# Block attention on image patches: one 2 MB load per unit in place of two 1 MB loads, with x and out laid out by unit

**Profile.** How to read it: one execution, slowest core, us unless ns; L and a number is a source line. 1 busy time by engine, 2 the same in 40 slices (tenths; PEclk the granted TensorE clock), 3 DMA queues, 4 the chain that set the end, 5 groups by cost and what they waited for, 6 DMA issues and landing times.

```text
span 210.3 us, 4551 instructions; the slowest of 8 cores (206.1 to 210.3 us)
## 1 busy us (share of the span) xinstructions
PE 187.2 (89%) x1703; PEld 75.9 (36%) x1703; DVE 129.6 (62%) x176; ACT 90.3 (43%) x206; POOL 1.8 (1%) x10
## 2 busy tenths in 40 slices
PE   6298999999999999999999999999999999976930
PEld 1023433425243434343433425252444343431500
DVE  0003066859577676767676859686776756675590
ACT  2035736362725444453636272635354555722000
POOL 3000000000000000000000000000000000000000
PEclk9759999999999999999999999999999999998896
DMA  5999999999999999999999999999999999997367
GB/s 165 238 312 322 342 340 347 334 348 325 408 293 209 305 330 302 255 372 289 292 375 307 330 333 325 299 335 364 270 376 324 412 368 333 368 365 317 144 288 297
DMA packets 9525, 66.57 MB, mean 316 GB/s; under 512 B 1184, under 2 KB 1312, under 8 KB 5408
## 3 DMA queue, kind: packets, MB, share of 16 engines
q1 hardware_dynamic: 9504, 66.28, 94.0%
HBM read 33.25 MB, written 33.03 MB: 315 GB/s over the span
## 4 chain that ended last, share of the span: by engine, by line
PE 77%; DVE 7%; issue 7%; DMA 4%; ACT 1%; DVEq 1%; SPq 0%; ACTq 0%
PE PS L334 39%; PE PS L374 16%; PE PS L360 10%; PE PS L346 9%; DMA par<-params 4%; DVE OF L274 4%; DVE X L283 3%; PE PS L352 2%; DVEq L43 1%; PE PS L319 1%; ACT QKG L203 1%; ACT QKG L205 0%; ACT QKG L208 0%; ACT E L221 0%; SPq L150 0%
## 5 line engine op out<-in xcount | busy, mean ns | idle before, releaser
L334 PE MATMUL PS<-X,par 128*32 128x512 f32 (+1 forms) x768 | 93.9, 608 | 4.4 <-DMA par<-params 4.1
L283 DVE SCALAR_TENSOR_TENSOR X<-PS,par,X 128x1024 f32<-128x1024 f32 (+1 forms) x64 | 78.1, 1261 | 28.5 <-PE PS L374 28.3
L208 ACT ACTIVATE QKG<-PS,par 128x512 f32<-128x512 f32 (+1 forms) x84 | 55.8, 680 | 66.9 <-PE PS L334 65.7
L334 PEld LDWEIGHTS PS<-X,par 128*32 128x32 f32 x768 | 20.8, 111 | 54.5 <-issue 52.8
L374 PE MATMUL PS<-OF,par 32*128 32x512 f32 (+1 forms) x256 | 37.4, 643 | 2.6 <-DVE X L283 2.1
L360 PE MATMUL PS<-GT,PT 128*128 128x256 f32 x128 | 31.8, 391 | 0.0
L269 DVE STREAM_TRANSPOSE GT<-QKG 128x1024 f32<-128x1024 f32 x16 | 19.3, 1205 | 17.6 <-ACT QKG L208 17.6
L360 PEld LDWEIGHTS PS<-GT,PT 128*128 128x128 f32 x128 | 23.2, 191 | 14.0 <-issue 11.5
L274 DVE STREAM_TRANSPOSE OF<-PS 128x1024 f32<-128x1024 f32 x16 | 19.9, 1241 | 7.7 <-PE PS L360 7.7
L346 PEld LDWEIGHTS PS<-QKG 128*64 128x64 f32 x512 | 16.7, 138 | 19.7 <-issue 19.7
L346 PE MATMUL PS<-QKG 128*64 128x64 f32 x512 | 18.4, 224 | 5.9 <-DVE OF L274 2.7
(11 more groups left out here) (14 smaller groups left out, 15.2 us busy)
## 6 DMA issues: line engine op xcount, KB each, us to landing
X<-x SPq DMA_DIRECT2D x16, 1024.0 KB, 20.0
out<-X SPq DMA_DIRECT2D x16, 1024.0 KB, 23.2
X<-x SPq DMA_DIRECT2D x16, 992.0 KB, 22.8
out<-X SPq DMA_DIRECT2D x16, 992.0 KB, 22.6
par<-params SPq DMA_DIRECT2D x1, 160.0 KB, 10.6
par<-params SPq DMA_DIRECT2D x1, 51.5 KB, 7.5
```

The costliest lines, as they stand in the source:

```text
L208: nc.scalar.activation(kept, made.rearrange("p (c t) -> p c t", c=PARTCOLS), ACT.Identity, bias=bias[:, kind:kind + 1]).then_inc(qkg_kept, 1)
L283: nc.vector.scalar_tensor_tensor(out=place, in0=PS[:, bank:bank + 2, 0:row_size(u)], scalar=bias[:, OUT_BIAS:OUT_BIAS + 1], in1=place, op0 ...
L334: mm = nc.tensor.matmul(PS[quarter(r), proj_bank(u, j), 0:row_size(u)], W[:, kind, :], slot_rows(u, h, r, 1), start=True, stop=True)
```

**Old kernel.**

| what | value |
|---|---|
| time, median of 3 runs | 212.69 us (211.96 to 214.14) |
| span of the profiled execution, slowest core | 210.3 us (the cores: 206.1 to 210.3) |
| PE busy | 187.2 us, 89% of the span |
| DVE busy | 129.6 us, 62% |
| ACT busy | 90.3 us, 43% |
| chain that ended last, on PE | 77% of the span |
| packets of the hardware queue | 9504, 66.28 MB, 94.0% of 16 engines' span |
| mean DMA rate | 316 GB/s |
| out<-X, issue to landing (median) | 23.2 us (1024 KB), 22.6 us (992 KB) |

**Task.**

```python
y = jnp.einsum('oc,bchw->bohw', w_ptg, x) + b_ptg[None, :, None, None]   # 64 -> 48 channels
y = jnp.pad(y, ...)                      # 504x504 to 512x512
y = pixel_unshuffle(y, LBS)              # LBS = 8
yg = pixel_unshuffle(y, BS)              # BS = 4: blocks of 16 tokens
...
sa = jax.nn.softmax(jnp.einsum('bik,bjk->bij', qn, qt), axis=2)
o = jnp.einsum('bij,bjc->bic', sa, g)
...                                      # both shuffles back, cut to 504x504
out = jnp.einsum('oc,bchw->bohw', w_out, o) + b_out[None, :, None, None]
return out + x
```

**Change tried.** In DRAM a unit's two halves lie side by side in each partition's run (16 KB in a 128-token unit), where before the two halves were two blocks one behind the other. Unit 0 is still loaded by halves, each on a semaphore of its own. Every other unit is loaded by one transfer on one semaphore per slot. Stores are still by halves; each now writes 8 KB runs at a stride of 16 KB. A reload of a slot waits for both of its stores before it is issued; before, each half waited for its own.

```diff
-        x_loaded = [[sem(f"x_loaded_{s}_{h}") for h in range(HALVES)] for s in range(SLOTS)]
+        first_loaded = [sem(f"first_loaded_{h}") for h in range(HALVES)]
+        x_loaded = [sem(f"x_loaded_{s}") for s in range(SLOTS)]
...
+        def loads(u):
+            return times(u) - (16 if u % SLOTS == 0 else 0)
...
         def dram_part(t, u, h):
             n, g = divmod(u, GROUPS)
-            first = 128 * (g * HALVES * part_size(0) + h * part_size(u))
-            return t[n, first:first + 128 * part_size(u)].rearrange("(p f) -> p f", p=128)
+            first = 128 * g * HALVES * part_size(0)
+            unit = t[n, first:first + 128 * HALVES * part_size(u)].rearrange("(p f) -> p f", p=128)
+            return unit if h is None else unit[:, h * part_size(u):(h + 1) * part_size(u)]
 
         def slot_part(u, h):
+            if h is None:
+                return X[:, u % SLOTS, 0:HALVES * part_size(u)]
             return X[:, u % SLOTS, h * part_size(u):(h + 1) * part_size(u)]
...
-            def load(u, h):
-                sp.dma_start(slot_part(u, h), dram_part(x, u, h)).then_inc(x_loaded[u % SLOTS][h], 16)
+            def load_first(h):
+                sp.dma_start(slot_part(0, h), dram_part(x, 0, h)).then_inc(first_loaded[h], 16)
+
+            def load(u):
+                sp.dma_start(slot_part(u, None), dram_part(x, u, None)).then_inc(x_loaded[u % SLOTS], 16)
...
             for u in range(1, SLOTS):
-                for h in range(HALVES):
-                    load(u, h)
+                load(u)
...
                 ahead = u + SLOTS - 1
-                for h in range(HALVES):
-                    if SLOTS <= ahead < UNITS:
-
+                if SLOTS <= ahead < UNITS:
+                    for h in range(HALVES):
                         sp.wait_ge(out_stored[ahead % SLOTS][h], times(ahead - SLOTS))
-                        load(ahead, h)
+                    load(ahead)
...
                     if kind == Q:
-                        pe.wait_ge(x_loaded[u % SLOTS][h], times(u))
+                        if u == 0:
+                            pe.wait_ge(first_loaded[h], 16)
+                        elif h == 0:
+                            pe.wait_ge(x_loaded[u % SLOTS], loads(u))
...
-    return pixels[:, :, :, :, :, t_range].transpose(1, 6, 0, 3, 4, 7, 5, 2)
+    return pixels[:, :, :, :, :, t_range].transpose(1, 0, 3, 6, 4, 7, 5, 2)
```

More of the change, by code:

```diff
@@ L156, in _ @@
             rest = slice(at["bias"].stop, params.shape[1])
-            load(0, 0)
+            load_first(0)
             sp.dma_start(par[:, first], params[:, first]).then_inc(w_loaded, 16)
-            load(0, 1)
+            load_first(1)
             sp.dma_start(par[:, rest], params[:, rest]).then_inc(rest_loaded, 16)
             for u in range(1, SLOTS):
-                for h in range(HALVES):
-                    load(u, h)
+                load(u)
             for u in range(UNITS):
```

**Outcome.** Run time went up by 0.55%.

The changed kernel took 214.52 us (median of 20 runs, 212.96 to 218.0), the kernel before 213.08 us in the same series (20 runs, 211.96 to 214.51). The ratio is 1.0055, 95% interval 1.0031 to 1.0079: slower by about 1.2 us (213.08 x 0.0055). The ratios here compare runs in which no die ran at a disturbed clock.

What follows compares the result with a forecast made beforehand. The prediction took TensorE to bound the kernel where the change acts. It added 0.4 us of new wait for unit 1 to 212.7 us, giving 213.1 us, with a range of 210.9 to 215.6 us.

Steps and rivals of the forecast that it cites:

- TensorE bounds the kernel, so a faster load of x has nothing to take away: Whole span: TensorE is busy for 89% and waits only for the parameters' transfer, 4.1 us at the start.
- Unit 1 is the tight place: Unit 1's first projection, at 19.55 us, now needs both halves, landing near 15.9 and 19.3 us; 0 to 1 us new wait.
- 0.4 us for that wait: Likeliest new wait before unit 1's first projection, out of 0 to 1 us; added to the time before.
- The slack of 0.2 us: Time to spare between unit 1's second half landing near 19.3 us and its first projection at 19.55 us.
- The late reloads cost nothing: Unit 15, the last reload: slack before its first projection falls from about 6 to 4 us, at no cost.
- The stores at the end as before: End of the kernel: the stores are as many and as large as before.
- The strongest way to a slower time: Unit 1 lands 2 to 3 us late on the slowest core, a late reload uses up its 4 us: 215.7 us.

**Why the prediction held, and where its size was off.**

**Main cause.** The kernel is slower by 0.55% (0.31 to 0.79%), about 1.2 us, because TensorE now needs all 1984 KB of unit 1 before the unit's first projection. With nothing changed in the kernel before but a wait for both halves, the ratio was 1.0058 (1.0019 to 1.0098). With the change kept and only unit 1 loaded by halves again, it was 0.9978 (0.9948 to 1.0009). On one chip these two intervals don't meet. In three kernels that needed unit 1 whole, two of them on that chip and one on another, the average core's span rose by 1.4 to 1.7 us; with unit 1 by halves it did not rise (208.19 us, against 208.53).

**TensorE bounds the kernel, so a faster load of x has nothing to take away: right as far as it was put to the test.** In the kernel before, TensorE waited for no load of x on any of the 8 cores. What a faster load would do is not shown, for the loads did not become faster. The layout alone gave 0.9988 (0.9954 to 1.0021). Fewer, longer packets (7344 instead of 9504) left the rate at 312 GB/s against 315. The Trainium skill, "DMA: Bandwidth & Descriptors", Rules for kernel authors, asks for 128 partitions and at least 1 MiB in a transfer for the full bandwidth. The trace agrees in so far as one step further, from about 1 MB to 2 MB, brought no rate.

**Unit 1 is the tight place: right, and no other loss was found.** The prediction read that unit 1's halves landed near 15.9 and 19.3 us, with its first projection at 19.55 us, and put 0 to 1 us of new wait there, 0.4 us likeliest. In the profiled execution of the changed kernel the same core waited 0.73 us, inside those bounds, and cores that the prediction had not looked at waited up to 2.6 us.

**The step that failed in size: 0.4 us for that wait; it measured about 1.2 us in the time.** By the interval that is 0.7 to 1.7 us, against 0 to 1 us put there. The slack of 0.2 us was read from one core, the last of the 8. Its parameters landed late, as on two others, and its first projections then ran 8.26 us, at a granted clock of 0.50 from 9 to 15 us, against 6.97 and 7.32 us on those two. The window of that core (as above; the granted clock is the third number from the end):

```profile
9.00:15.00 6.00, 5.75 (x28) 1.59 (x32) 0.00 (x0) 1.65 (x3) 0.00 (x0) 0.50 1.00 309
```

The seven others started unit 1 at 16.6 to 18.7 us in the kernel before, each ahead of the landing of its second half (17.7 to 19.3 us), so they had no slack at all. This is one of them, core 3: TensorE starts unit 1 at 16.98 us, and the second half, issued at 3.5 us, lands at 18.0 us.

```profile
16.98 3.02 PE L334 MATMUL PS<-X,par 128*32 128x496 f32 x24
L150 SPq DMA_DIRECT2D X<-x x1: 474/474/474, 3.5 to 3.5; - x1
DMA to landing us min/median/max: 14.5/14.5/14.5
```

With the change all 8 waited, 0.7 to 2.6 us, and started it at 18.9 to 21.0 us. The first transpose of P that follows moved from a median of 20.6 to 23.3 us, and from 22.50 to 23.94 us on the last core. The time is that of the slowest core, but which core that is isn't settled there: in the changed kernel's profiled execution the core that ended last had the first of these transposes. It lost its time later: 1.58 us idle near 109 us, and 7 us instead of 4.5 on the last stores. So the 1.2 us can't be added up from the waits. What the runs show is that the average core loses more than the slowest: with the changed kernel run again on another chip the slowest core's span rose by 0.3 us and the average core's by 1.4 us.

Luck had a small part: of the 1.4 us between the 213.1 us forecast and the 214.52 us measured, 0.4 us are the kernel before, which stood at 212.69 us in the three runs used and at 213.08 us in the series. The range was 4.7 us wide, about four times the loss.

**A term that was missing: the granted clock behind the wait.** On 4 of the 8 cores the three projections behind the wait took 3.97 to 4.40 us instead of 3.02, at a granted clock of 0.62 on one of them. With the wait on both halves alone, two cores ran them at 0.50 (1.2 GHz) in 5.19 us, and they were the last. When the wait was filled with other products, the group took 3.01 to 3.02 us on all cores, but the kernel was still at 1.0051 (1.001 to 1.0091). The fill delayed one core that had nothing left to wait for; whether that is why nothing was gained isn't shown. How much of the loss the clock makes is open.

**The late reloads cost nothing: right, with some luck.** The prediction gave unit 15 about 4 us of slack once it is needed whole. That too was read from one core. Over all 8 cores of the kernel before, the last load landed 0.6 to 7.2 us ahead of the unit's first projection, and 0.6 us would have been little. In the changed kernel it landed 2.0 to 7.7 us ahead, no core waited for a reload, and with 14 loads merged but not unit 1 the time was that of before.

**The stores at the end as before: right for the time.** Strided stores are in the kernel with the layout alone, which took no longer (0.9988). In single executions with the new layout the last store of a core took up to 8.9 us to land, against 5.7 us at most with the old one.

**The strongest way to a slower time was half true.** It had unit 1 land 2 to 3 us late on the slowest core and a reload come late. Waits of over 2 us came, but on cores that had been early, and no reload was late.

**What to carry to other kernels.**

A merged load lands as a whole, so the first use waits for the last byte. Where the engine that bounds the kernel is fed from a queue that has just been filled, keep the first units in the pieces in which they are used, and merge from the point on where loads run ahead. With unit 1 by halves and unit 2 merged, four cores still waited 0.56 to 0.73 us for unit 2, which the time didn't show. Here the merge moved the wait for unit 1's second half ahead of three projections, and the kernel with such waits alone took 1.0058 of the time. The Trainium skill's "DMA: Bandwidth & Descriptors", Rules for kernel authors, says to issue early, compute, and "wait on its semaphore late".

Read the slack of such a wait on all cores. A core that is last for another reason hides that the others have none, and any of them can become the last. Where the slowest core differs from run to run, compare the mean span of the cores too.

**What had not been expected of the hardware.**

A wait of TensorE of some 2 us can cost nearly as much again: in the kernel with the wait for both halves the group behind a wait of 2.32 us took 5.19 us instead of 3.02. It does not always: in the changed kernel a wait of 1.49 us was followed by 3.01 us, while in the kernel with the wait for both halves one of 1.57 us was followed by 4.40 us.

In its profiled execution the kernel before loses time near 54 us that the changed kernel doesn't. Its output projection of half a unit (L374, 8 matmuls as the trace counts them) took 1.50 to 2.33 us on 7 cores and 1.14 us on one; in the changed kernel the group near 58 us took 1.14 us on all 8. This is the slowest case, core 0 on PE's timeline of the kernel before, and beside it the changed kernel's core 0:

```profile
54.13 2.33 PE L374 MATMUL PS<-OF,par 32*128 32x512 f32 x8
56.38 1.99 PE L360 MATMUL PS<-GT,PT 128*128 128x256 f32 x8
```

```profile
58.53 1.14 PE L386 MATMUL PS<-OF,par 32*128 32x512 f32 x8
59.60 1.99 PE L372 MATMUL PS<-GT,PT 128*128 128x256 f32 x8
```

What holds PE inside the group isn't shown (the profile calls it issue), and no run here tests it. In these two executions it gives the changed kernel back a part: from the first to the fifth turn of P the median core's delay shrinks from 2.6 to 2.0 us (64.8 against 66.9 us), and the last core's from 1.4 to 0.8 us (66.76 against 67.58 us). Stalls of this kind, of up to 1.6 us, come later on single cores of either kernel: core 0 of the kernel before stood 1.49 us near 158 us, core 6 of the changed one 1.58 us near 109 us. Each is large beside the 1.2 us of this case, so a single execution can't show that difference.
